# Query scale folded into the norm, and the query halves dealt anew between VectorE, ScalarE and GpSimd

## Chip, cores, metric

One Trainium2 chip (trn2), eight cores, the same program on each; the batch of 64 entries is dealt out eight to a core, and nothing is exchanged between cores. The metric is the device time of the slowest core in microseconds.

## What is computed

Gated cross-attention of 256 queries on 120 context rows (16 heads of 16), then a mixture of 16 experts, two for each token. Sizes: x (64, 256, 256), context (64, 120, 256).

```python
def xattn(k, q, v, mask, Wk, bk, Wq, bq, Wv, bv, Wo, bo):       # k and v are the context, q the normed x
    kp, qp, vp = heads(k @ Wk + bk), heads(q @ Wq + bq), heads(v @ Wv + bv)
    att = einsum('bhqd,bhkd->bhqk', qp, kp) / sqrt(hd)
    att = softmax(where(causal & mask, att, -1e9))
    return merge(einsum('bhqk,bhkd->bhqd', att, vp)) @ Wo + bo

def reference(...):
    x = x + tanh(g_xattn) * xattn(ctx, layernorm(x), ctx, mask, ...)
    x = x + tanh(g_ffn) * ffn(layernorm(x))    # router, top 2 of 16, capacity 32 a expert and entry, silu gate
    return x
```

## The kernel before

A core works on its eight entries b = 0 to 7 in eight steps of attention, then on the experts in two groups of four entries. Each engine has its program written out by hand, in `step(b)`; there is no planner, and each wait is on a counter that the named step of another engine raises. So the order in each `step` is the order of the engine's queue.

The steps overlap three entries. In step b TensorE makes the maxima and scores of entry b, turns the heads of b - 1 back and projects them (`attend`), and turns and projects the inputs of b + 1 (`turn_inputs` L1153, `project_kv` L1170, `project_q` L1177). VectorE and GpSimd meanwhile norm the input of b + 2: `moments_in`, on GpSimd `scale_in` (veps, then rstd by pow with exponent -0.5), then `norm_in` writes `xn`.

High accuracy comes from pairs of halves. A value is rounded to the fast type fp32r (the high half), and the remainder, a subtraction, is the low half. That holds for `xnT` (ScalarE high L499, VectorE low L760), for the context `cT` (ScalarE high L495, GpSimd low in `low_context` L367), for keys (`kcat`) and for queries (`qcat`, four copies of each head: high, low, high, low).

Queries in the kernel before: VectorE adds the bias to both tiles of 128 tokens (`bias_q`, L789, `qf`). The factor 1/4 and the mask of empty rows are in `qscale`, one number per token, made in `rows` (L744, L746). ScalarE scales and rounds the high half of tile 0 (`split_q`, L511), VectorE that of tile 1 (L796), and VectorE makes both low halves with four scalar_tensor_tensor (L804). TensorE turns them in four quarters `qT0a qT0b qT1a qT1b` (L1204), and ScalarE casts each out of PSUM into `qT` (L545). TensorE's maxima of the next step read tile 0 first.

GpSimd in step b: `allowed(b+2)` (mask times causal, L340 to L343), `scale_out(b-1)` (L381, L383, the second norm's scale), `scale_in(b+2)` (L360, L362), then behind `xn(b+2)` `with_bias(b+1)` (`xb`, L375), in steps 2 to 5 `low_half(b-2)` (`xl`, L388, the experts' input), `mask_rows(b+2)` (L352, L354) and `low_context(b+2)` (L367). `project_kv` of step b + 1 waits for the last of these and for `xnT`'s low half. Three places of VectorE matter besides: `norm_again(b-1)` (`xn2`, L722), `choose_first(0)` at the end of step 5 (L853 to L862) and `choose_second(0)` at the end of step 6 (L868 to L880), the router's choice for the first group, whose result `oh2` TensorE's `rank(0)` (L1336) reads behind the first maxima of step 7. ScalarE takes the exponentials between the two.

DMA: x, mask and context of entry b + 2 are issued by ScalarE's queue in step b (`load`), x behind `xb(b)`, the context behind the low half of the entry before; weights come on SyncE's queue.

Of the kernel before, what the change touches and what calls it, by code (L numbers as in the profile page):

```python
# [34 lines left out]
P = 128  # L35
# [13 lines left out]
EPS = 1e-5  # L49
SLOTS = E * CAP  # L50
# [21 lines left out]
def build(nc, x, ctx_in, mask, g_x, g_f, Wk, bk, Wq, bq, Wv, bv, Wo, bo, w_r, w_fc, w_gate, w_proj,  # L72
          c_ident, c_upper, c_causal, c_iota, c_first, c_shift, out):
    st = ExitStack()
    with st:
# [142 lines left out]
        gps_a = steps("gps_a", "veps rstd")  # L218
# [4 lines left out]
        dve_a = steps("dve_a", "xn xl kf klo qf qhi1 qlo0 qlo1")  # L223
# [4 lines left out]
        act_a = steps("act_a", "xnT khi qhi0 kTa qT0a qT0b qT1a qT1b")  # L228
# [103 lines left out]
        def _(gp):  # L332
# [24 lines left out]
            def scale_in(b):  # L357

                gp.wait_ge(dve_n.sem, dve_n.upto("aggr", b))
                nc.gpsimd.tensor_tensor(veps[:, :], mv[:, :, 1], epst[:, :], ALU.add).then_inc(gps_a.sem, 1)  # L360
                gp.wait_ge(gps_a.sem, gps_a.upto("veps", b))
                nc.gpsimd.tensor_tensor(rstd[:, :], veps[:, :], power[:, :], ALU.pow).then_inc(gps_a.sem, 1)  # L362
# [47 lines left out]
            def step(b):  # L410
# [5 lines left out]
                if nxt2 and b == 1:  # L416
                    allowed(b + 2)
                if nxt2:
# [6 lines left out]
                if nxt2:  # L425
                    mask_rows(b + 2)
                    low_context(b + 2)
# [14 lines left out]
            gp.wait_ge(dve_a.sem, dve_a.upto("qlo1", 0))  # L442
# [29 lines left out]
        def _(act):  # L472
# [34 lines left out]
            def split_q(b):  # L507
                act.wait_ge(dve_a.sem, dve_a.upto("qf", b))
                if b == 0:
                    act.wait_ge(dve_r.sem, dve_r.upto("row", 0))  # L510
                nc.scalar.activation(qcat[:, 0, :, 0:4:2, :], qf[:, 0, :].rearrange("p (h d) -> p h d", h=H)  # L511
                                     .unsqueeze(2).broadcast_to([P, H, 2, HD]), ACT.Copy,
                                     scale=qscale[:, b % 2, 0:1]).then_inc(act_a.sem, 1)

# [27 lines left out]
            def turn_q(b, t):  # L542
                for f in range(2):
# [73 lines left out]
            def step(b):  # L617
# [21 lines left out]
                if nxt:  # L639
                    split_q(b + 1)  # L640
# [35 lines left out]
            split_q(0)  # L676
# [29 lines left out]
        def _(dve):  # L706
# [78 lines left out]
            def bias_q(b):  # L785
                if b == 0:
                    dve.wait_ge(bq_in, 16)
                dve.wait_ge(pe_a.sem, pe_a.upto("q", b))
                V.tensor_tensor(qf[:, :, :], ps["in"][1][:, :].rearrange("p (t c) -> p t c", t=TT),  # L789
                                bqb[:, :].unsqueeze(1).broadcast_to([P, TT, C]), ALU.add).then_inc(dve_a.sem, 1)  # L790

            def split_q(b):
                dve.wait_ge(dve_r.sem, dve_r.upto("row", b))
                scale = qscale[:, b % 2, 1:2]
                dve.wait_ge(dve_a.sem, dve_a.upto("qf", b))
                V.tensor_scalar(qcat[:, 1, :, 0:4:2, :], heads(qf[:, 1, :]).unsqueeze(2).broadcast_to([P, H, 2, HD]),  # L796
                                scale, None, ALU.mult).then_inc(dve_a.sem, 1)
                for t in range(TT):
                    if t:
                        dve.wait_ge(dve_a.sem, dve_a.upto("qhi1", b))  # L800
                    else:
                        dve.wait_ge(act_a.sem, act_a.upto("qhi0", b))
                    for r in (1, 3):
                        ins = V.scalar_tensor_tensor(qcat[:, t, :, r, :], heads(qf[:, t, :]), qscale[:, b % 2, t:t + 1],  # L804
                                                     qcat[:, t, :, 0, :], ALU.mult, ALU.subtract)
                    ins.then_inc(dve_a.sem, 1)
# [204 lines left out]
            def step(b):  # L1011
# [24 lines left out]
                if nxt:  # L1036
                    bias_q(b + 1)
                if nxt2:
# [3 lines left out]
                if nxt:  # L1042
                    split_q(b + 1)
# [525 lines left out]
```

## Time and profile before

| | us |
|---|---|
| median of 3 runs (lowest, highest) | 265.76 (264.5, 269.08) |
| the profiled execution's own time | 263.29 |
| its span on the slowest core, core 2 (all cores: 255.7 to 261.5) | 261.5 |
| TensorE busy | 235.2 (90%) |
| VectorE busy | 193.8 (74%) |
| ScalarE busy | 144.6 (55%) |
| GpSimd busy | 95.5 (37%) |

TensorE's first maxima of steps 0 to 7 start at 18.38, 39.99, 59.34, 78.24, 97.28, 117.97, 136.77 and 156.41 us; step 4 also holds the router's product for the first group. Attention ends near 173.8, and the experts take the rest.

PE is TensorE and PEld its weight loads, DVE VectorE, ACT ScalarE, POOL GpSimd, SP SyncE. Times in the trace count from the first instruction of the core. A row that merges several instructions of one line gives their common stretch. Idle time in brackets names who ended it.

### The profile page before, as it was taken

To read this page: it belongs to the slowest core of one execution; us is meant where nothing else is said; L and a number is where in the kernel's file an instruction comes from. 1 tells how busy PE (TensorE), PEld (TensorE's weight loads), DVE (VectorE), ACT (ScalarE), POOL (GpSimd) and SP (SyncE) were. 2 spreads that over 40 slices of the span, in tenths; PEclk is the share of its full clock that TensorE was granted. 3 is DMA by queue.
4 is the path that set the end of the run, shared out by engine and by line. 5 is a ranking of instruction groups with operands and counts; after the bars stand their busy time and mean duration, and the time that the engine had idled before them with its cause. 6 is when DMAs were issued, how large, how long until landed. Compare 5 with 4: busy or idle time off the path is not lost. (4 is left out here: it accounts for less than half of the span.)

```text
span 261.5 us, 5302 instructions; the slowest of 8 cores (255.7 to 261.5 us)
## 1 busy us (share of the span) xinstructions
PE 235.2 (90%) x2018; PEld 194.1 (74%) x2018; DVE 193.8 (74%) x471; ACT 144.6 (55%) x291; POOL 95.5 (37%) x143
## 2 busy tenths in 40 slices
PE   8777699999998998999998997999999898998793
PEld 2555578968977978968977976778988466994682
DVE  1287678887977978967999898355678894663965
ACT  2363297597597597587596595374234442234510
POOL 5266435125237146127135200100133085575320
PEclk9999999999999999999999999799999999999999
DMA  6891357623523723002000000000000471324435
GB/s 127 132 187 45 56 153 152 174 84 64 147 97 64 176 68 67 0 3 64 0 4 0 3 0 3 0 0 3 0 3 1 132 193 43 120 80 111 152 103 201
DMA packets 24824, 19.65 MB, mean 75 GB/s; under 512 B 4192, under 2 KB 24032, under 8 KB 24800
## 3 DMA queue, kind: packets, MB, share of 16 engines
q1 hardware_dynamic: 18896, 13.42, 20.2%
q10 hardware_dynamic: 4944, 3.28, 6.2%
q0 software_dynamic: 960, 2.62, 3.9%
q8 instruction: 16, 0.26, 0.4%
q14 instruction: 8, 0.07, 0.1%
HBM read 14.60 MB, written 4.72 MB: 74 GB/s over the span
## 5 line engine op out<-in xcount | busy, mean ns | idle before, releaser
L381 POOL TENSOR_TENSOR veps<-mv,epst 128x2 f32<-128x2 f32 x8 | 1.6, 197 | 68.2 <-DVE mv L717 68.2
L754 DVE TENSOR_REDUCE shiftq<-ps_score 128x4 fp32r<-128x480 f32 x32 | 19.5, 650 | 6.9 <-PE ps_score L1231 6.8
L532 ACT ACTIVATE work<-ps_score 120x512 f32<-120x512 f32 x32 | 17.6, 612 | 6.6 <-PE ps_score L1258 6.6
L754 DVE TENSOR_REDUCE shiftq<-ps_max 128x4 fp32r<-128x480 f32 x32 | 19.5, 651 | 1.1 <-PE ps_max L1231 1.1
L1409 PE MATMUL ps_out<-wp,hid 128*32 128x256 f32 x256 | 16.3, 383 | 2.9 <-DVE kcat L979 1.5
L1204 PEld LDWEIGHTS ps_in<-ident_r,qcat 128*128 128x128 f32 x128 | 12.1, 140 | 7.9 <-DVE qcat L804 3.6
L1257 PE MATMUL ps_score<-qT,kbd 128*120 128x256 f32 x64 | 16.4, 288 | 1.8 <-ACT shiftT L518 1.8
L545 ACT CAST qT<-ps_in 128x512 fp32r<-128x512 f32 x32 | 17.4, 605 | 0.9 <-PE ps_in L1204 0.9
L532 ACT ACTIVATE work<-ps_max 120x512 f32<-120x512 f32 x32 | 17.7, 627 | 0.0
L1294 PE MATMUL ps_out<-back_rows,turn_rows 128*128 128x256 f32 x64 | 16.8, 410 | 0.2 <-ACT turn_rows L555 0.2
L1271 PE MATMUL ps_out<-work,vext 120*32 120x256 f32 x256 | 16.9, 384 | 0.0
L1257 PE MATMUL ps_max<-qT,kbd 128*120 128x256 f32 x64 | 16.6, 293 | 0.0
L1204 PE MATMUL ps_in<-ident_r,qcat 128*128 128x128 f32 x128 | 14.4, 254 | 1.8 <-DVE qcat L804 1.4
L1258 PE MATMUL ps_max<-shiftT,shift 128*120 128x256 f32 x64 | 16.0, 281 | 0.0
L1258 PE MATMUL ps_score<-shiftT,shift 128*120 128x256 f32 x64 | 15.8, 281 | 0.0
L1170 PE MATMUL ps_in<-wkv,cT 128*120 128x512 f32 x42 | 11.5, 409 | 4.7 <-POOL cT L367 2.9
L518 ACT CAST shiftT<-ps_max 128x256 fp32r<-128x256 f32 x16 | 5.2, 376 | 17.7 <-PE ps_max L1241 17.7
L1409 PEld LDWEIGHTS ps_out<-wp,hid 128*32 128x32 f32 x256 | 7.5, 109 | 9.8 <-DVE hid L965 2.2
L1294 PEld LDWEIGHTS ps_out<-back_rows,turn_rows 128*128 128x128 f32 x64 | 12.5, 204 | 2.1 <-ACT turn_rows L555 0.4
L804 DVE SCALAR_TENSOR_TENSOR qcat<-rows_qy,qscale,qcat 128x256 fp32r<-128x256 f32 x32 | 13.5, 484 | 0.1
L1231 PE MATMUL ps_max<-kbd,qT 128*128 128x240 f32 x64 | 13.3, 324 | 0.0
L1231 PE MATMUL ps_score<-kbd,qT 128*128 128x240 f32 x64 | 13.3, 324 | 0.0
(223 smaller groups left out, 699.8 us busy)
## 6 DMA issues: line engine op xcount, KB each, us to landing
wg<-in_L_ffn_w_gate SPq DMA_DIRECT2D x4, 512.0 KB, 5.4
wf<-in_L_ffn_w_fc SPq DMA_DIRECT2D x4, 512.0 KB, 7.2
wp<-in_L_ffn_w_proj SPq DMA_DIRECT2D x4, 512.0 KB, 8.4
xin<-in_x ACTq DMA_DIRECT2D x6, 256.0 KB, 2.9
out<-x SPq DMA_DIRECT2D x5, 256.0 KB
outputs<-staged SPq DMA_DIRECT2D x2, 512.0 KB, 3.8
out<-x ACTq DMA_DIRECT2D x3, 256.0 KB
in_rows<-in_ctx ACTq DMA_DIRECT2D x6, 120.0 KB, 3.7
```

The costliest lines, as they stand in the source:

```text
L532: nc.scalar.activation(pT[0:S2, 2 * u:2 * u + 2, :], score_banks[u % 4][0:S2, :] .rearrange("p (h t) -> p h t", h=2), ACT.Exp).then_inc(ac ...
L545: nc.scalar.copy(qT[:, 4 * f:4 * f + 4, t * P:(t + 1) * P], ps["in"][f][:, :].rearrange("p (g t) -> p g t", g=4)).then_inc(act_a.sem, 1)
L754: V.tensor_reduce(shiftq[:, s, t, quad // 2, 4 * (quad % 2):4 * (quad % 2) + 4], score_banks[u % 4][:, 0:4 * SP2].rearrange("p (h k) -> p ...
L804: ins = V.scalar_tensor_tensor(qcat[:, t, :, r, :], heads(qf[:, t, :]), qscale[:, b % 2, t:t + 1], qcat[:, t, :, 0, :], ALU.mult, ALU.subt ...
L1170: ins = mm(ps["in"][0][0:S2, :], cT[:, x, c, :], wkv[:, w, c, :], start=n == 0, stop=n == len(pairs) - 1)
L1204: ins = tr(ps["in"][f][:, g * P:(g + 1) * P].bitcast(F32R), flat(qcat[:, t])[:, (4 * f + g) * P:(4 * f + g + 1) * P], ident_r[:, :])
L1231: ins = mm(bank[:, p * 2 * SP2:(p + 1) * 2 * SP2], qT[:, g, t * P:(t + 1) * P], kbd[:, HP * g:HP * (g + 1), :].rearrange("p h k -> p (h k) ...
L1257: mm(dst, kbd[:, h, 0:S2], qT[:, u, :], start=True, stop=False)
L1258: ins = mm(dst, shift[:, h % MH, :], shiftT[:, h // MH, :], start=False, stop=True)
L1271: ins = mm(bank[32 * j:32 * (j + 1), (g % 2) * T:(g % 2 + 1) * T], vext[:, b % 2, 4 * g + j, :], pT[0:S2, 4 * g + j, :], start=True, stop= ...
L1294: ins = mm(ps["out"][1][:, t * C:(t + 1) * C], yT[:, c, t * P:(t + 1) * P], wo[:, c, :], start=c == 0, stop=c == CC - 1)
L1409: ins = mm(ps["out"][f][j * CAP:(j + 1) * CAP, (q % 2) * C:(q % 2 + 1) * C], hid[:, e, b * CAP:(b + 1) * CAP], wp[:, e, :], start=True, st ...
```

## The change

`qscale` leaves the split of the queries. From entry 2 on GpSimd multiplies rstd by it (one more 128x2 instruction, so `xn`, and with it the product, is already scaled), and `bias_q` adds bias times scale to the product, one instruction for each tile. For entries 0 and 1 the norm isn't scaled: there `bias_q` first makes bias times scale in `y` and then product times scale plus `y`. The high halves of both tiles are plain copies on VectorE (`high_queries`), ahead of `rows` and `norm_again`. The low halves are two subtractions on GpSimd (`low_queries`), behind `xn2(b-1)` and ahead of `scale_in(b+2)`; for entry 0 they are VectorE's. The cast of the last quarter `qT1b` goes from ScalarE to VectorE, behind `norm_in` and ahead of `choose_first` and `choose_second`. On GpSimd `low_context(b+2)` goes ahead of `mask_rows(b+2)`. TensorE waits for the same data under new names.

```diff
...
+FIRST = 2
...
-        gps_a = steps("gps_a", "veps rstd")
+        gps_a = steps("gps_a", "veps pow rstd")
...
-        dve_a = steps("dve_a", "xn xl kf klo qf qhi1 qlo0 qlo1")
+        dve_a = steps("dve_a", "xn xl kf klo sb qf0 qf1 qhi0 qhi1")
+        dve_h = steps("dve_h", "qT1b")
+        dve_q, gps_q = steps("dve_q", "qlo0 qlo1"), steps("gps_q", "qlo0 qlo1")
...
-        act_a = steps("act_a", "xnT khi qhi0 kTa qT0a qT0b qT1a qT1b")
+        act_a = steps("act_a", "xnT khi kTa qT0a qT0b qT1a")
...
-                nc.gpsimd.tensor_tensor(rstd[:, :], veps[:, :], power[:, :], ALU.pow).then_inc(gps_a.sem, 1)
+                nc.gpsimd.tensor_tensor(rstd[:, :], veps[:, :], power[:, :], ALU.pow).then_inc(gps_a.sem, 2 if b < FIRST else 1)
+                if b >= FIRST:
+                    gp.wait_ge(dve_r.sem, dve_r.upto("row", b))
+                    gp.wait_ge(gps_a.sem, gps_a.upto("pow", b))
+                    nc.gpsimd.tensor_tensor(rstd[:, :], rstd[:, :], qscale[:, b % 2], ALU.mult).then_inc(gps_a.sem, 1)
+
+            def low_queries(b):
+
+                for t in range(TT):
+                    gp.wait_ge(dve_a.sem, dve_a.upto(f"qhi{t}", b))
+                    nc.gpsimd.tensor_tensor(qcat[:, t, :, 1:4:2, :], qf[:, t, :].rearrange("p (h d) -> p h d", h=H).unsqueeze(2)
+                                            .broadcast_to([P, H, 2, HD]), qcat[:, t, :, 0:4:2, :], ALU.subtract).then_inc(gps_q.sem, 1)
...
             def low_context(b):
...
                 if nxt2 and b == 1:
...
+                if nxt:
+                    if prev:
+                        gp.wait_ge(dve_d.sem, dve_d.upto("xn2", b - 1))
+                    low_queries(b + 1)
                 if nxt2:
                     scale_in(b + 2)
...
                 if nxt2:
+                    low_context(b + 2)
                     mask_rows(b + 2)
-                    low_context(b + 2)
...
             mask_rows(0)
...
-            gp.wait_ge(dve_a.sem, dve_a.upto("qlo1", 0))
+            gp.wait_ge(dve_q.sem, dve_q.upto("qlo1"))
...
             scale_in(1)
...
-            def split_q(b):
-                act.wait_ge(dve_a.sem, dve_a.upto("qf", b))
-                if b == 0:
-                    act.wait_ge(dve_r.sem, dve_r.upto("row", 0))
-                nc.scalar.activation(qcat[:, 0, :, 0:4:2, :], qf[:, 0, :].rearrange("p (h d) -> p h d", h=H)
-                                     .unsqueeze(2).broadcast_to([P, H, 2, HD]), ACT.Copy,
-                                     scale=qscale[:, b % 2, 0:1]).then_inc(act_a.sem, 1)
-
             def shifts(b):
...
             def turn_q(b, t):
-                for f in range(2):
+                for f in range(2 - t):
...
                 if cur:
...
-                if nxt:
-                    split_q(b + 1)
                 if cur:
...
-            split_q(0)
...
             turn_k(0)
...
             def bias_q(b):
+                dve.wait_ge(dve_r.sem, dve_r.upto("row", b))
...
+                if b < FIRST:
+                    for t in range(TT):
+                        ins = V.tensor_scalar(y[:, t, :], bqb[:, :], qscale[:, b % 2, t:t + 1], None, ALU.mult)
+                    ins.then_inc(dve_a.sem, 1)
+                    dve.wait_ge(dve_a.sem, dve_a.upto("sb", b))
...
-                V.tensor_tensor(qf[:, :, :], ps["in"][1][:, :].rearrange("p (t c) -> p t c", t=TT),
-                                bqb[:, :].unsqueeze(1).broadcast_to([P, TT, C]), ALU.add).then_inc(dve_a.sem, 1)
-
-            def split_q(b):
-                dve.wait_ge(dve_r.sem, dve_r.upto("row", b))
-                scale = qscale[:, b % 2, 1:2]
-                dve.wait_ge(dve_a.sem, dve_a.upto("qf", b))
-                V.tensor_scalar(qcat[:, 1, :, 0:4:2, :], heads(qf[:, 1, :]).unsqueeze(2).broadcast_to([P, H, 2, HD]),
-                                scale, None, ALU.mult).then_inc(dve_a.sem, 1)
-                for t in range(TT):
-                    if t:
-                        dve.wait_ge(dve_a.sem, dve_a.upto("qhi1", b))
+                for t in range(TT):
+                    product, scale = ps["in"][1][:, t * C:(t + 1) * C], qscale[:, b % 2, t:t + 1]
+                    if b < FIRST:
+                        V.scalar_tensor_tensor(qf[:, t, :], product, scale, y[:, t, :], ALU.mult, ALU.add).then_inc(dve_a.sem, 1)
                     else:
-                        dve.wait_ge(act_a.sem, act_a.upto("qhi0", b))
-                    for r in (1, 3):
-                        ins = V.scalar_tensor_tensor(qcat[:, t, :, r, :], heads(qf[:, t, :]), qscale[:, b % 2, t:t + 1],
-                                                     qcat[:, t, :, 0, :], ALU.mult, ALU.subtract)
-                    ins.then_inc(dve_a.sem, 1)
+                        V.scalar_tensor_tensor(qf[:, t, :], bqb[:, :], scale, product, ALU.mult, ALU.add).then_inc(dve_a.sem, 2 - t)
+
+            def high_queries(b):
+                for t in range(TT):
+                    dve.wait_ge(dve_a.sem, dve_a.upto(f"qf{t}", b))
+                    V.tensor_copy(qcat[:, t, :, 0:4:2, :], heads(qf[:, t, :]).unsqueeze(2).broadcast_to([P, H, 2, HD])
+                                  ).then_inc(dve_a.sem, 1)
+
+            def turn_q(b):
+                dve.wait_ge(pe_a.sem, pe_a.upto("qT1b", b))
+                V.tensor_copy(qT[:, 4:8, P:2 * P], ps["in"][1][:, :].rearrange("p (g t) -> p g t", g=4)).then_inc(dve_h.sem, 1)
+
+            def low_queries():
+
+                for t in range(TT):
+                    dve.wait_ge(dve_a.sem, dve_a.upto(f"qhi{t}", 0))
+                    V.tensor_tensor(qcat[:, t, :, 1:4:2, :], heads(qf[:, t, :]).unsqueeze(2).broadcast_to([P, H, 2, HD]),
+                                    qcat[:, t, :, 0:4:2, :], ALU.subtract).then_inc(dve_q.sem, 1)
...
             def turn_k(b):
...
                 if nxt:
...
+                    high_queries(b + 1)
                 if nxt2:
                     rows(b + 2)
                 if prev and cur:
                     norm_again(b - 1)
-                if nxt:
-                    split_q(b + 1)
                 if nxt2:
                     moments_in(b + 2)
...
                 if nxt2:
                     norm_in(b + 2)
+                if nxt:
+                    turn_q(b + 1)
...
             rows(0)
...
-            split_q(0)
+            high_queries(0)
+            low_queries()
...
             turn_k(0)
+            turn_q(0)
             moments_in(1)
             norm_in(1)
...
             def turn_q(b, t):
-                pe.wait_ge(dve_a.sem, dve_a.upto(f"qlo{t}", b))
+                if b:
+                    pe.wait_ge(gps_q.sem, gps_q.upto(f"qlo{t}", b - 1))
+                else:
+                    pe.wait_ge(dve_q.sem, dve_q.upto(f"qlo{t}"))
...
-                        pe.wait_ge(act_a.sem, act_a.upto(f"qT{t}b", b))
+                        pe.wait_ge(act_a.sem, act_a.upto(("qT0b", "qT1a")[t], b))
+                    if u == 4:
+                        pe.wait_ge(dve_h.sem, dve_h.upto("qT1b", b))
...
-                    pe.wait_ge(act_a.sem, act_a.upto("qT1b", LAST))
+                    pe.wait_ge(dve_h.sem, dve_h.upto("qT1b", LAST))
...
-                                pe.wait_ge(act_a.sem, act_a.upto(f"qT1{'ab'[c]}", LAST))
+                                pe.wait_ge(act_a.sem, act_a.upto("qT1a", LAST))
+                                pe.wait_ge(dve_h.sem, dve_h.upto("qT1b", LAST))
...
```

## Rows read from the trace of the kernel before

**Rows 1.** busy time of each engine in stretches: step 3 and step 6

```profile
core 2: us, PE busy (x) PEld busy (x) DVE busy (x) ACT busy (x) POOL busy (x), PEclk, DMA share, GB/s
78.24:97.28 19.04, 18.33 (x161) 15.97 (x160) 16.06 (x41) 14.28 (x31) 7.83 (x14) 1.00 0.43 106
...
136.77:156.41 19.64, 18.44 (x161) 16.03 (x161) 18.53 (x42) 14.18 (x31) 6.25 (x9) 1.00 0.00 1
```

**Rows 2.** timeline of TensorE: start us, us, instruction, idle before and releaser

```profile
82.16 1.66 PE L1170 MATMUL ps_in<-wkv,cT 128*120 128x512 f32 x6 [0.71 <-POOL cT L367]
83.66 0.61 PE L1231 MATMUL ps_score<-kbd,qT 128*128 128x240 f32 x4
...
141.19 1.63 PE L1170 MATMUL ps_in<-wkv,cT 128*120 128x512 f32 x6 [1.20 <-DVE xnT L760]
```

**Rows 3.** waits by engine and line: us in total, times, longest us

```profile
PE ps_in L1170 <- POOL cT L367: 2.9, 5, 0.7
```

**Rows 4.** timeline of GpSimd (POOL), end of step 2 and step 3

```profile
75.30 0.20 POOL L360 TENSOR_TENSOR veps<-mv,epst 128x2 f32<-128x2 f32 x1 [3.85 <-DVE mv L717]
75.58 0.69 POOL L362 TENSOR_TENSOR rstd<-veps,power 128x2 f32<-128x2 f32 x1
...
78.54 1.28 POOL L388 TENSOR_TENSOR xl<-xn,xh 128x512 fp32r<-128x512 f32 x1
79.78 0.59 POOL L352 TENSOR_TENSOR maskneg<-back_rows,anyk 128x240 bf16<-128x240 f32 x1
...
81.41 0.69 POOL L367 TENSOR_TENSOR cT<-in_rows,cT 128x240 fp32r<-128x240 f32 x1
```

**Rows 5.** timeline of VectorE (DVE) in step 3 and behind it

```profile
80.37 0.69 DVE L760 TENSOR_TENSOR xnT<-ps_in,xnT 128x512 fp32r<-128x512 f32 x1 [0.27 <-ACT xnT L499]
...
83.86 0.42 DVE L770 TENSOR_TENSOR in_rows<-ps_in,biases 120x256 f32<-120x256 f32 x1 [0.63 <-PE ps_in L1170]
...
90.60 0.74 DVE L722 TENSOR_SCALAR xn<-x,mv,rstd 128x256 f32<-128x256 f32 x2
...
91.65 1.67 DVE L804 SCALAR_TENSOR_TENSOR qcat<-rows_qy,qscale,qcat 128x256 fp32r<-128x256 f32 x4
...
97.92 1.22 DVE L754 TENSOR_REDUCE shiftq<-ps_score 128x4 fp32r<-128x480 f32 x2 [1.67 <-PE ps_score L1231]
```

**Rows 6.** groups of instructions by form: count, busy us, mean ns, idle before

```profile
L394 POOL TENSOR_TENSOR xn<-xn,pk 128x512 f32<-128x512 f32 x4 | 4.1, 1056 | 0.0
...
L796 DVE TENSOR_SCALAR qcat<-rows_qy,qscale 128x512 fp32r<-128x512 f32 x8 | 4.0, 495 | 0.1
```

**Rows 7.** timelines of VectorE and TensorE at the start

```profile
13.66 0.17 DVE L746 TENSOR_SCALAR qscale<-anyk 128x2 f32<-128x2 f32 x1
...
15.22 1.81 DVE L804 SCALAR_TENSOR_TENSOR qcat<-rows_qy,qscale,qcat 128x256 fp32r<-128x256 f32 x4
...
18.30 0.75 DVE L712 BATCH_NORM_STATS2 stat<-xin 128x6 f32<-128x256 f32 x2
...
20.72 0.73 DVE L722 TENSOR_SCALAR turn_rows<-xin,mv,rstd 128x256 f32<-128x256 f32 x2 [1.38 <-issue]
...
17.60 0.94 PE L1204 MATMUL ps_in<-ident_r,qcat 128*128 128x128 f32 x8 [0.43 <-ACT qT L545]
```

**Rows 8.** timelines of VectorE and TensorE around steps 6 and 7

```profile
135.94 1.30 DVE L855 TENSOR_TENSOR glog<-glog,gm 128x128 f32<-128x128 f32 x1
...
154.64 0.29 DVE L868 SCALAR_TENSOR_TENSOR p<-oh,prob 128x128 f32<-128x128 bf16 x1
...
156.26 0.29 DVE L879 TENSOR_TENSOR oh<-eq,wm 128x128 bf16<-128x128 f32 x1
...
157.59 0.22 PE L1336 MATMUL ps_in<-oh,upper 128*128 128x64 bf16 x2
```

**Rows 9.** timeline of TensorE in step 7

```profile
161.65 0.66 PE L1287 MATMUL ps_out<-ident,rows_qy 128*128 128x128 f32 x4 [1.38 <-DVE rows_qy L822]
```

**Rows 10.** busy times and granted clock (PEclk) of the stretch behind it

```profile
162.98:166.58 3.60, 3.60 (x11) 2.79 (x11) 0.86 (x2) 0.00 (x0) 0.00 (x0) 0.53 0.00 0
```

## The prediction

> **What bounds the kernel now.** I first read the page's busy shares, then the busy time of each engine step by step, then each engine's timeline over one step, and last the two ends of the attention part. Steps are those of the loop over the entries; S is the time since TensorE's first maxima of a step. TensorE is busy in 18.33 of the 19.04 us of a middle step, and its chain is nearly without holes [rows 1]. The hole that repeats is ahead of `project_kv` (L1170): 0.71 us idle, released by GpSimd's `cT`. Rows of TensorE that follow each other without a wait overlap by 0.16 us (82.16 + 1.66 = 83.82, the next starts at 83.66), so the hole costs 0.71 + 0.16 = 0.87 us [rows 2]. In steps 1 to 5 together these five idle times are 2.9 us [rows 3], with 5 x 0.16 they cost 3.7. In step 6 the same product waits 1.20 us, but for VectorE's `xnT` [rows 2]. So perfect steps 1 to 6 could give at most 3.7 + 1.4 = 5.1 us.
>
> Why `cT` is late is seen on GpSimd: `xb`, `xl`, then three mask instructions (79.78 to 81.41, 1.63 us), and only then `cT`, ending at 82.10, when TensorE starts [rows 4].
>
> **The gain: context ahead of the masks.** Moved up, `cT` starts 1.63 us earlier if all else stays. TensorE could start the product 0.87 us earlier, at S + 3.05, and what it also needs, the low half of `xnT` on VectorE, ends at 81.06, S + 2.8 [rows 5]. The masks are wanted a step later and cost nothing. VectorE would follow: it sat idle 0.63 us ahead of the key bias, which waits for the product [rows 5]. So 0.87 us of a middle step is there to take.
>
> **What GpSimd now does before that.** `low_queries` puts two 128x512 subtractions behind `xn2` of the entry before and ahead of `scale_in`. The chain is then low queries, veps, pow, the new mult, norm on VectorE, `xb`, `xl`, `cT`. The nearest rows for one subtraction are 1.06 us (L394, one operand repeated over an inner axis, as here [rows 6]) and 1.28 (L388, none [rows 4]); I take 1.06 for its like form and keep 1.3. veps takes 0.28 us to the next start, pow 0.69, the mult 0.28 (128x2 as veps), the norm 0.8, `xb` and `xl` 1.25 each from start to start, `cT` 0.7 [rows 4, 5]. Sum: 2.1 + 0.3 + 0.7 + 0.3 + 0.8 + 2.5 + 0.7 = 7.4 us; with 1.3 us a piece 7.9.
>
> Ahead of it lies VectorE. The product at 82.16 led to `xn2`'s end at 91.34, 9.2 us later [rows 2, 5]. Of this the idle 0.63 us may go. The bias, one instruction of 128x512 out of PSUM (0.69 us for L760 of that form), becomes two 128x256 scalar_tensor_tensor; four in L804 took 1.67 us, so two take 0.84: +0.2 [rows 5]. The two high copies now come ahead of `xn2`, 128x512 from memory to memory; L796, of that form, took 0.49 us, so at most 1.0, and less where they overlap: +0.85 [rows 6]. That makes 9.65 us, or 10.3 if the idle time stays. The loop from product to product is 17.0 to 18.2 us, and 18.7 with the dearest subtractions. TensorE alone needs 19.04 - 0.87 = 18.17. The two are about equal: GpSimd's spare time is used up. I take 0.7 us of gain in each of steps 3 and 4, whose chain holds `xl` (0.3 at the dear end), and the whole hole in steps 1, 2 and 5, which is 3.7 - 2 x 0.87 = 1.96 us. Gain 3.4 us, at least 2.5, at most 3.7.
>
> Everything else in a middle step costs nothing as long as its cover holds. The first low query is done 1.1 us behind `xn2`, while TensorE turns queries about 2 us behind it. ScalarE loses `split_q` and one cast, but TensorE did not wait for it, so there is no gain. The fourth cast of turned queries goes to VectorE (0.69 us, as L760 of the same size out of PSUM) into an idle time of 1.67 us ahead of the maxima [rows 5]. It can only begin when TensorE has turned the last quarter, at S + 0.2 of the next step, and ends at S + 0.9, 0.2 us later than the maxima could begin; but ScalarE's `xnT`, which VectorE waits for next, comes at S + 2.1 [rows 5], so this is hidden too. The ends of steps 5 and 6 have no such cover, see below.
>
> GpSimd and VectorE hold each other up: the 128x128 subtraction at 135.94 took 1.30 us, beside GpSimd's work, where one at 156.26 took 0.29 [rows 8]. The Trainium skill, "SBUF — State Buffer", section "Who interferes with whom", says that an instruction of VectorE with two SBUF inputs, or one in a two-port mode such as a copy, and one of GpSimd block each other for the whole instruction. By it the first high copy would also wait for the end of `scale_out`'s pow, some 0.3 us, which would leave 0.4 us of gain in steps 3 and 4.
>
> **Cost one, the start.** VectorE now casts the last quarter of entry 0's queries ahead of `moments_in(1)`. Before, the low queries ran from 15.22 to 17.03, the moments began at 18.30 and the norm at 20.72 [rows 7]. After, counted from the mask scale's end at 13.83: bias times scale 0.7, product plus bias 0.84, high 0.9, low 1.3 (two of 0.69 overlapping a little), so low half 0 is done at 17.0 where it was at 16.1, and TensorE's turns and ScalarE's casts move by 0.8. TensorE ended the last quarter at 17.60 + 0.94 = 18.5, now 19.3; VectorE's cast ends at 20.0, and the moments start at 20.1, 1.8 us late. Moments 1.0, then GpSimd's veps and pow 1.0, put the norm at 22.2: 1.5 us late. Behind it stand TensorE's turn of entry 1 and GpSimd's low weights, context, masks and `xb(0)`, which ScalarE's loads wait for; I find no slack there. +1.5 us (0.8 if only the first shift counts).
>
> **Cost two, the end of step 5.** `choose_first(0)` filled VectorE's idle time before the maxima of step 6, whose start is 136.77 [rows 1, 8]. Now the cast, which cannot begin before 136.9, stands ahead of it. In S of step 6: cast to 0.9, the maximum to 1.2, the subtraction held by `xl` to 2.3, the next held by `cT` to 3.1, two more of 0.3 to 3.7, two maxima to 4.9, `xnT`'s low half to 5.55. The product of step 6 began at 141.19, S + 4.42 [rows 2]. Cost 5.55 - 4.42 = 1.1 us, and this step has no gain.
>
> **Cost three, the end of step 6.** `choose_second(0)` began at 154.64 and had `oh2` at 156.55; step 7 starts at 156.41 and TensorE's `rank(0)` at 157.59, S + 1.18 [rows 1, 8]. Now it begins at S + 0.9, its 1.9 us end at S + 2.8, and rank starts at S + 2.85: +1.7 us. Nothing in step 7 takes this back, as the maxima behind it need both engines. If TensorE's later work had slack, costs two and three would be half: 0.5 and 0.8.
>
> **Sum.** -3.4 + 1.5 + 1.1 + 1.7 = +0.9 us. The profiled execution took 263.29 us, a span of 261.5 and 1.8 around it; it becomes 264.2. The median of the runs shown is 265.76, 2.5 above the profiled one, so 266.7 in its terms.
>
> **Rivals.**
> Clean gain: the costs lie beside other work. -3.4 us and none to half of the costs (0, or 0.8 + 0.5 + 0.8 = 2.1) is 262.4 to 264.5. For it speaks that only single waits at the ends are touched; against it, that the cast stands ahead of the selection in VectorE's order and cannot start earlier. Chance 0.22.
> Slower, through the clock. Here TensorE idled 1.38 us ahead of 161.65, and the granted clock over 162.98 to 166.58 was 0.53, nearly the 1.2 GHz level: about 3.4 of its 3.6 us at half rate, so 1.6 us lost [rows 9, 10]. New idle times of about 2 us arise in steps 0, 6 and 7. If each brings such a stretch, the time is 265.76 + 0.9 + 4.8 = 271.5; below three it isn't over 2%. Against it: the wait of 1.20 us in step 6 brought no fall, that step's clock is 1.00 [rows 1, 2]. Chance 0.13.
> GpSimd becomes the bound. If a strided low half takes 1.8 us, the loop is 19 us, steps 3 and 4 gain nothing, and the norm of the next entry comes late: 1.96 gained of 3.4, so +0.9 + 1.4 = +2.3, 268.1. L394 and L388 speak against 1.8 [rows 4, 6]. Chance 0.14.
> All holes close, also step 6's, and step 7's clock stays up: -5.1 - 1.6 = -6.7, 259.1. It would need the selection to be free. Chance 0.06.
> My forecast keeps 0.45.
>
> **Numbers.** A difference under about 2%, 5.3 us, can't be told from none here. The forecast, the clean gain and the GpSimd case lie within it (0.81, of which I give 0.03 to either side for the runs' scatter), the last rival is faster, the clock slower: faster 0.09, same 0.75, slower 0.16. The range takes the clean gain at its low end and two stretches at the low clock at its high end (266.7 + 3.2, and 0.6 for scatter): 262.0 to 270.5.
>
> **What would show it.** The gain: no idle time ahead of L1170 in steps 1, 2 and 5, under 0.4 us in 3 and 4, middle steps of 18.2 to 18.5 us. The start: the norm of entry 1 begins at 22.2. Cost two: the product of step 6 begins over 5 us after the step does. Cost three: rank starts some 2.8 us into step 7. The forecast is wrong if middle steps are as long as before (GpSimd's piece is dearer), or if start and step 7 are as short as before (the cover was there). Mean clocks under 0.98 on most cores would speak for the clock rival.

## The result, and the profile after

The changed kernel took 267.14 us in the median of four runs (266.42 to 268.79), the kernel before 265.13 in the runs beside it: a ratio of 1.014, 95% interval 1.009 to 1.019. That is +3.6 us by the ratio, where +0.9 was forecast; the ratio leaves out executions in the slower state, in which the cores of one die show a lower clock, and the medians of all executions lie 2.0 us apart. The profiled execution took 266.42 us.

| | before | after |
|---|---|---|
| span, slowest core (all cores) | 261.5 (255.7 to 261.5) | 264.6 (256.7 to 264.6) |
| TensorE busy | 235.2 (90%) | 239.4 (90%) |
| VectorE busy | 193.8 (74%) | 192.0 (73%) |
| ScalarE busy | 144.6 (55%) | 136.1 (51%) |
| GpSimd busy | 95.5 (37%) | 117.1 (44%) |

The busy totals hide what happened. Cut at TensorE's first maxima, the trace gives each step's length. On core 5, whose experts took the same time in both (85.04 and 84.86 us, where other cores lost to waits for the staged transfers and to low clock there), the steps were:

| core 5, us | before | after | difference |
|---|---|---|---|
| up to step 0 | 16.74 | 17.43 | +0.69 |
| step 0 | 21.65 | 22.01 | +0.36 |
| steps 1 to 5 | 19.45, 18.94, 19.05, 20.66, 18.78 | 19.14, 18.07, 18.06, 19.38, 18.34 | -3.89 |
| step 6 | 19.68 | 22.11 | +2.43 |
| step 7, to the first dispatch | 15.71 | 17.28 | +1.57 |
| experts | 85.04 | 84.86 | -0.18 |
| span | 255.7 | 256.7 | +1.0 |

The gain was there in full; the ends took it, and step 6 took more than forecast. Over the eight cores the first dispatch starts at 171.8 us before and 173.5 after (medians). The span of the slowest core, core 2, grew by 3.1 us: up to the dispatch it is 0.7 earlier (173.76, 173.09), through a start 1.36 earlier, and its experts took 91.53 us for 87.73, two stretches at low clock among them. The expert part was 83.4 to 93.3 us over the cores of all profiled executions, whatever the kernel; whether the change has a share in it stays open.

These are the busy times of steps 3 and 6 on core 2, and of a stretch inside step 6 (columns as in [rows 1]):

```profile
76.31:94.39 18.08, 18.08 (x161) 15.99 (x161) 15.46 (x40) 13.22 (x29) 10.99 (x17) 1.00 0.43 111
132.11:154.32 22.21, 19.64 (x160) 17.39 (x159) 16.32 (x36) 13.29 (x29) 10.01 (x11) 0.92 0.00 1
138.50:142.50 4.00, 4.00 (x19) 3.68 (x18) 3.22 (x9) 2.25 (x4) 0.00 (x0) 0.57 0.00 0
```

In step 3 TensorE is busy in all 18.08 us, where it was in 18.33 of 19.04 [rows 1]. Step 6 has a granted clock of 0.92 where it was 1.00: the third row holds a stretch at the 1.2 GHz level, which begins at 138 to 142 us on each of the eight cores, and on none before.

The context's low half (`cT`) on GpSimd now comes first, and TensorE's product follows without idle time, against [rows 4] and [rows 2]:

```profile
71.42 2.54 POOL L375 TENSOR_TENSOR qcat<-rows_qy,qcat 128x512 fp32r<-128x512 f32 x2 [1.21 <-DVE xn L729]
73.91 0.20 POOL L363 TENSOR_TENSOR veps<-mv,epst 128x2 f32<-128x2 f32 x1
74.19 0.69 POOL L365 TENSOR_TENSOR rstd<-veps,power 128x2 f32<-128x2 f32 x1
75.02 0.19 POOL L369 TENSOR_TENSOR rstd<-rstd,qscale 128x2 f32<-128x2 f32 x1
76.12 1.32 POOL L389 TENSOR_TENSOR xb<-xin,biases 128x512 f32<-128x512 f32 x1 [0.91 <-DVE turn_rows L729]
77.38 1.30 POOL L402 TENSOR_TENSOR xl<-xn,xh 128x512 fp32r<-128x512 f32 x1
78.62 0.73 POOL L381 TENSOR_TENSOR cT<-in_rows,cT 128x240 fp32r<-128x240 f32 x1
79.28 0.61 POOL L355 TENSOR_TENSOR maskneg<-back_rows,anyk 128x240 bf16<-128x240 f32 x1
```

```profile
79.40 1.67 PE L1191 MATMUL ps_in<-wkv,cT 128*120 128x512 f32 x6
...
137.89 1.93 PE L1191 MATMUL ps_in<-wkv,cT 128*120 128x512 f32 x6 [2.57 <-DVE xnT L767]
...
157.09 0.23 PE L1362 MATMUL ps_in<-oh,upper 128*128 128x64 bf16 x2 [1.72 <-DVE oh L897]
161.15 0.66 PE L1313 MATMUL ps_out<-ident,rows_qy 128*128 128x128 f32 x4 [1.38 <-DVE rows_qy L840]
```

With S the start of a step, at TensorE's first maxima, the product starts at S + 3.09 in step 3 (79.40 - 76.31), and at 3.05 to 3.10 in steps 1 to 5 on every core. In step 6 it starts at S + 5.78 (S + 4.42 before, [rows 2]). `rank` starts at S + 2.77 of step 7 (154.32). The waits of the core add this up, against [rows 3]:

```profile
PE ps_in L1191 <- DVE xnT L767: 3.2, 2, 2.6
```

VectorE around the start of step 6 (132.11), against [rows 8]:

```profile
131.15 0.74 DVE L729 TENSOR_SCALAR turn_rows<-xin,mv,rstd 128x256 f32<-128x256 f32 x2 [1.14 <-issue]
132.31 0.69 DVE L817 CAST qT<-ps_in 128x512 fp32r<-128x512 f32 x1 [0.42 <-PE ps_in L1228]
132.92 0.28 DVE L871 TENSOR_REDUCE gm<-glog 128x8 f32<-128x128 f32 x1
133.23 1.43 DVE L873 TENSOR_TENSOR glog<-glog,gm 128x128 f32<-128x128 f32 x1
134.69 0.67 DVE L875 SCALAR_TENSOR_TENSOR eq<-glog,first 128x128 f32<-128x128 f32 x1
135.40 0.29 DVE L878 TENSOR_REDUCE wm<-eq 128x8 f32<-128x128 f32 x1
135.72 0.29 DVE L880 TENSOR_TENSOR oh<-eq,wm 128x128 bf16<-128x128 f32 x1
135.93 1.22 DVE L761 TENSOR_REDUCE shiftq<-ps_score 128x4 fp32r<-128x480 f32 x2
137.06 0.68 DVE L767 TENSOR_TENSOR xnT<-ps_in,xnT 128x512 fp32r<-128x512 f32 x1
```

The choice of the first expert group stands between the cast and `xnT`, and the norm of entry 7 ends 0.2 us before the step instead of 1.1 before it (before, then after, with the low queries on GpSimd that its scale waits for):

```profile
134.97 0.74 DVE L722 TENSOR_SCALAR turn_rows<-xin,mv,rstd 128x256 f32<-128x256 f32 x2
```

```profile
127.25 2.55 POOL L375 TENSOR_TENSOR qcat<-rows_qy,qcat 128x512 fp32r<-128x512 f32 x2 [1.23 <-DVE xn L729]
```

And VectorE at the start, against [rows 7]:

```profile
11.12 0.17 DVE L753 TENSOR_SCALAR qscale<-anyk 128x2 f32<-128x2 f32 x1
...
15.85 0.66 DVE L830 CAST kbd<-ps_score 64x480 fp32r<-64x480 f32 x1
17.26 0.69 DVE L817 CAST qT<-ps_in 128x512 fp32r<-128x512 f32 x1 [0.76 <-PE ps_in L1228]
17.87 0.74 DVE L719 BATCH_NORM_STATS2 stat<-xin 128x6 f32<-128x256 f32 x2
...
20.10 0.74 DVE L729 TENSOR_SCALAR turn_rows<-xin,mv,rstd 128x256 f32<-128x256 f32 x2 [1.21 <-issue]
```

The transfers of the mask land at other times on each core, so the start is counted from the mask scale: to the norm of entry 1 it was 20.72 - 13.66 = 7.06 us and is 8.98.

### The profile page after: what moved, and what is told of

It reads as the page before. It is cut to its first block and busy times, and to the rows that moved or that the text cites. A ratio compares the mean times of both kernels' runs of the same rounds, so it can differ in the third digit from the quotient of the medians.

```text
span 264.6 us, 5317 instructions; the slowest of 8 cores (256.7 to 264.6 us)
## 1 busy us (share of the span) xinstructions
PE 239.4 (90%) x2018; PEld 197.6 (75%) x2018; DVE 192.0 (73%) x469; ACT 136.1 (51%) x275; POOL 117.1 (44%) x163
## 3 DMA queue, kind: packets, MB, share of 16 engines
q1 hardware_dynamic: 18896, 13.42, 19.8%
## 5 line engine op out<-in xcount | busy, mean ns | idle before, releaser
L1436 PE MATMUL ps_out<-wp,hid 128*32 128x256 f32 x256 | 19.2, 435 | 3.0 <-DVE kcat L997 1.7
L375 POOL TENSOR_TENSOR qcat<-rows_qy,qcat 128x512 fp32r<-128x512 f32 x14 | 17.9, 1298 | 7.5 <-DVE xn L729 7.1
L761 DVE TENSOR_REDUCE shiftq<-ps_max 128x4 fp32r<-128x480 f32 x32 | 19.5, 650 | 1.8 <-PE ps_max L1257 1.8
L761 DVE TENSOR_REDUCE shiftq<-ps_score 128x4 fp32r<-128x480 f32 x32 | 19.4, 648 | 0.0
L1436 PEld LDWEIGHTS ps_out<-wp,hid 128*32 128x32 f32 x256 | 8.5, 119 | 11.2 <-issue 3.6
L1283 PE MATMUL ps_max<-qT,kbd 128*120 128x256 f32 x64 | 15.9, 282 | 0.0
L555 ACT CAST qT<-ps_in 128x512 fp32r<-128x512 f32 x24 | 13.4, 594 | 3.3 <-PE ps_in L1228 3.3
L1257 PE MATMUL ps_score<-kbd,qT 128*128 128x240 f32 x64 | 14.8, 349 | 0.0
L1198 PE MATMUL ps_in<-wq,xnT 128*128 128x256 f32 x84 | 13.6, 300 | 0.0
```

Source lines behind the costliest of these rows:

```text
L375: nc.gpsimd.tensor_tensor(qcat[:, t, :, 1:4:2, :], qf[:, t, :].rearrange("p (h d) -> p h d", h=H).unsqueeze(2) .broadcast_to([P, H, 2, HD] ...
L761: V.tensor_reduce(shiftq[:, s, t, quad // 2, 4 * (quad % 2):4 * (quad % 2) + 4], score_banks[u % 4][:, 0:4 * SP2].rearrange("p (h k) -> p ...
L1198: ins = mm(ps["in"][1][:, t * C:(t + 1) * C], xnT[:, x, c, t * P:(t + 1) * P], wq[:, w, c, :], start=n == 0, stop=n == len(pairs) - 1)
L1257: ins = mm(bank[:, p * 2 * SP2:(p + 1) * 2 * SP2], qT[:, g, t * P:(t + 1) * P], kbd[:, HP * g:HP * (g + 1), :].rearrange("p h k -> p (h k) ...
L1283: mm(dst, kbd[:, h, 0:S2], qT[:, u, :], start=True, stop=False)
L1436: ins = mm(ps["out"][f][j * CAP:(j + 1) * CAP, (q % 2) * C:(q % 2 + 1) * C], hid[:, e, b * CAP:(b + 1) * CAP], wp[:, e, :], start=True, st ...
```

## The experiments

In what follows the length of a step is the one that cores without a fall of the clock in it share, and each ratio is to the kernel before, measured beside the run.

**One part alone: only the order on GpSimd.**

```diff
 # the kernel before, GpSimd's step
-                    mask_rows(b + 2)
                     low_context(b + 2)
+                    mask_rows(b + 2)
```

> The kernel before with one edit: the context's low half goes ahead of the mask rows on GpSimd. Theory: the holes ahead of L1170 came from this order alone; GpSimd there has no low queries, so the context is ready early, the product starts at S + 3.05 in steps 1 to 5, middle steps take 18.1 us, step 6 and 7 stay at 19.6 and 15.7 (17.3 on a core whose clock falls there), and the time drops by 3.7 us, to about 261.4 where before has 265.1 (ratio 0.986). Rival: the shorter middle steps of the changed kernel came from the work taken off ScalarE and VectorE; then middle steps stay at 19.0 and the ratio is 1.00.

Measured 262.69 us, ratio 0.996 [0.991, 1.001]. Middle steps 18.33, product at S + 3.06, step 6 19.7, step 7 15.7. So the two swapped lines take 0.71 us off a middle step, not the 0.9 expected, and 2.5 us off steps 1 to 5 together (96.35 to 93.85 on core 0). The ratio falls short of the 0.986 expected and doesn't tell the whole from no gain; the steps do show one. The changed kernel's 18.07 has another 0.26 from somewhere else, and its step 4 another 0.60 (19.99 and 19.39).

**That part undone.** The changed kernel with the same two lines swapped back.

> The changed kernel with the order on GpSimd put back: mask rows ahead of the context's low half. Theory: with the low queries in front GpSimd has no spare time, so the context comes 1.7 us later; the product waits about 0.5 us in step 2, 1.6 in steps 3 and 4, 0.6 in step 5 and not in step 1: +4.3 us over the changed kernel, 271.4. Rival (relief of ScalarE and VectorE made the gain): middle steps stay at 18.1 us and the time at 267.1.

Measured 269.98 us, ratio 1.025 [1.015, 1.036]; steps 2 to 5 are 0.4, 1.45, 1.45 and 0.2 us longer than in the changed kernel (0.5, 1.6, 1.6 and 0.6 expected), and the product of steps 3 and 4 starts at S + 4.66. TensorE's product and GpSimd's chain, step 3, core 5:

```profile
85.10 1.65 PE L1191 MATMUL ps_in<-wkv,cT 128*120 128x512 f32 x6 [1.47 <-POOL cT L381]
```

```profile
82.70 0.61 POOL L355 TENSOR_TENSOR maskneg<-back_rows,anyk 128x240 bf16<-128x240 f32 x1
...
84.34 0.71 POOL L381 TENSOR_TENSOR cT<-in_rows,cT 128x240 fp32r<-128x240 f32 x1
```

The rest of the change costs steps 3 and 4 on its own, since GpSimd's chain got longer (1.47 us idle here, 0.71 before). This also gives the loop through GpSimd: with the masks in it a step is 19.52 us, the masks take 1.64 (82.70 to 84.34), so by this estimate it is 17.9 without them, just under TensorE's 18.06.

**The cast behind the choice.** VectorE's cast of the last turned quarter moved behind `choose_first` and `choose_second`.

> The changed kernel with VectorE's cast of the last quarter moved behind the router's choices at the ends of steps 5 and 6. Theory for step 7: the whole loss of 1.6 us is the choice waiting behind the cast; here the choice is done before step 7 starts, the cast ends at S + 0.9, and rank starts at about S + 1.2: -1.6 us. Step 6: the choice can start only when the norm of entry 7 is done, which GpSimd's low queries made late (0.2 us before the step where it was 1.1), and its subtractions are held by xb and xl again: the product of step 6 still starts near S + 5.8 and the clock still falls at about 139 us. In all 265.5 us. Rival: the cast alone made step 6 late too; then its product starts at S + 4.5, the clock stays up, and the time is 263.

Measured 266.5 us, ratio 1.011 [1.001, 1.022]. Step 7 went from 17.3 to 15.72, so cost three is the cast's place, all of it. Step 6 stayed at 22.3 with a fall of the clock, and 20.86 on the one core without: its product came at S + 5.87, no earlier than in the changed kernel, so here the cast's place isn't what counts. That core, 7, idled as long as the seven that had a fall (2.63 to 2.69 us):

```profile
140.92 1.64 PE L1191 MATMUL ps_in<-wkv,cT 128*120 128x512 f32 x6 [2.66 <-DVE xnT L767]
```

**The cast back on ScalarE.**

> The changed kernel with the fourth cast back on ScalarE everywhere. Theory: VectorE is free of it at the start, in step 6 and in step 7. Start to the norm of entry 1: 1.0 us earlier; step 6: product at S + 5.2 instead of 5.75; step 7: 1.6 us shorter; middle steps stay at 18.1 us, as ScalarE was never what TensorE waited for: -3.1 us, 264.0, and one or two us less again if the clock does not fall in step 6. Rival: ScalarE needs the relief to keep the 18.1 us steps; then they are 18.7 and the time is that of the changed kernel.

Measured 263.36 us, ratio 0.999 [0.993, 1.005]. Step 0 fell from 22.0 to 21.2, step 7 to 15.64, step 5 from 18.34 to 18.06, the middle steps stayed at 18.06: the cast on VectorE bought nothing there. Step 1 got longer on five cores, 19.6 to 19.7 for 19.14; why stays open. The product of step 6 still started at S + 5.27, where the kernel before has S + 4.42. Of the 1.35 us that the change put it off, the cast is thus 0.5; the other 0.85 is the norm of entry 7, which the choice follows and which ends 0.2 us before the step (133.22 on core 2) here too:

```profile
132.25 0.74 DVE L728 TENSOR_SCALAR turn_rows<-xin,mv,rstd 128x256 f32<-128x256 f32 x2 [1.12 <-issue]
```

This run also prices the clock, as four cores had a fall in step 6 and four had none. Step 6 on core 2 and on core 7:

```profile
133.22:154.93 21.71, 19.65 (x160) 17.38 (x159) 17.80 (x40) 13.79 (x30) 9.61 (x11) 0.92 0.01 1
```

```profile
131.00:151.29 20.29, 18.20 (x161) 15.95 (x159) 17.78 (x39) 13.69 (x30) 9.96 (x11) 1.00 0.00 1
```

The same work, the same idle time ahead of the product (2.06 and 2.08 us), and 1.42 us between them.

**The choice in three pieces, in the changed kernel.** VectorE idled behind the norm of entry 6 and ahead of that of entry 7; the router's logits are there a step earlier.

```diff
+                if b == GB + 1:
+                    earliest(0)              # the multiply with the order
                 if nxt2:
                     norm_in(b + 2)
+                if b == GB:
+                    choose_first(0)          # maximum and difference only
                 if nxt:
                     turn_q(b + 1)
...
                 if b == GB + 1:
-                    choose_first(0)
+                    earliest_chosen(0)       # second maximum and comparison
```

> The changed kernel with the choice of the first expert group cut in three pieces: maximum and difference (1.7 us) behind the norm of entry 6, where VectorE idles 1.9 us ahead of its first score maximum; the multiply with the order (1.3 us) ahead of the norm of entry 7, where it idles 1.1 us; the last two (0.6 us) where all five stood. Theory (late cast, late norm and choice add up on VectorE ahead of the low half of entry 7): 3.0 us leave that chain, the key/value product of step 6 moves from 5.75 us to 3.1 to 4.0 us after the step's start, the fall of the clock on all eight cores at 138 to 142 us goes away, and step 6 falls from 22.1 to 18.4 to 19.3 us; the whole falls by about 3 us to 264. Rival (GpSimd's low queries alone hold the norm of entry 7, and with it the product): the product stays later than 5 us and step 6 stays above 21.5.

Measured 263.82 us, ratio 1.003 [1.000, 1.007]. Step 6 fell from 22.1 to 19.38 on all cores, no core had a fall in it, and the product started at S + 4.4, later than the 3.1 to 4.0 expected:

```profile
137.26 1.60 PE L1201 MATMUL ps_in<-wkv,cT 128*120 128x512 f32 x6 [1.16 <-DVE xnT L767]
```

An idle time of 1.16 us brought no fall, as 1.20 had not before [rows 2]. The rival falls: GpSimd's low queries alone don't hold the product beyond 5 us. The cast holds it from 3.3 to 4.4, as the next run shows.

**The same, with the cast on ScalarE.**

> The changed kernel with the fourth cast back on ScalarE (263.4 us in its own run) and the choice in the same three pieces. Theory: with neither cast nor choice ahead of it, the product of step 6 begins 3.1 to 3.4 us into the step (5.27 without the pieces), step 6 takes 18.1 to 18.6 us (20.3 without a fall of the clock, 21.7 with one) and no core has a fall there; steps 0 to 7 sum to about 149 us against 153.4 before, the whole 260 to 261.5 us. Rival as above: product later than 4.5 us, whole 263.

Measured 261.01 us, ratio 0.990 [0.983, 0.997]. Step 6 18.26, product at S + 3.3, step 7 15.66.

**The same pieces in the kernel before**, with the new order alone.

> The kernel before with the context's low half ahead of the mask rows (262.7 us in its own run) and the choice in the same three pieces, no query work moved. Theory: the product of step 6 moves from 4.48 us to 3.1 to 3.7 us after the step's start and step 6 falls from 19.7 to 18.4 to 19.0 us; the rest is unchanged (middle steps 18.33), the whole 261.4 to 262. If the rival held (only GpSimd's low queries delay that product) it had no reason to be late here at 4.48 and nothing would move.

Measured 261.62 us, ratio 0.989 [0.982, 0.996]. The product of step 6 came at S + 3.06 and step 6 fell from 19.7 to 18.3. So the swap and the pieces without any of the query work are worth as much as with it (0.989 and 0.990). Its middle steps of 18.33 show where the 0.26 us go. ScalarE, then TensorE of this kernel in step 3 (75.10 to 93.43) on core 5:

```profile
86.32 0.72 ACT L511 ACTIVATE qcat<-rows_qy,qscale 128x512 fp32r<-128x512 f32 x1
86.93 1.09 ACT L532 ACTIVATE work<-ps_max 120x512 f32<-120x512 f32 x2
...
89.79 0.65 ACT L559 COPY hid<-ps_in 128x512 f32<-128x512 f32 x1
```

```profile
87.38 0.28 PE L1268 MATMUL ps_score<-shiftT,shift 128*120 128x256 f32 x1
87.58 0.38 PE L1267 MATMUL ps_max<-qT,kbd 128*120 128x256 f32 x1
87.79 0.28 PE L1268 MATMUL ps_max<-shiftT,shift 128*120 128x256 f32 x1
```

ScalarE works without a gap from its first exponential (85.34) to the casts of turned queries, 0.61 us of it the scaled high copy (86.32 to 86.93). TensorE's products of the scores start 0.12 us apart elsewhere, here 0.20 and 0.21: together 0.17 us late, and there the program waits for an exponential to free the PSUM bank.

**That copy moved behind the exponentials.**

> The kernel before with the context's low half ahead of the mask rows, and ScalarE's scaled high copy of the queries behind its last exponentials instead of between them. It asks where the 0.26 us went by which the middle steps of the changed kernel (18.07) are shorter than those of the reordering alone (18.33). If the high copy held back the exponentials that TensorE waits for, the middle steps fall to 18.07 here too (whole -1.3 us). If it is ScalarE's total work of a step, or the queries' own chain, nothing moves or the steps get longer, since VectorE's low queries wait for this copy (18.3 to 19).

Measured 263.16 us, ratio 0.992 [0.987, 0.998]; middle steps 18.33 as without the move, step 6 20.0. Its place is not the point; left open were ScalarE's total, or the low halves that left VectorE.

**The copy moved to VectorE**, on top of the order and the pieces; GpSimd gets nothing.

```diff
-            def split_q(b):                  # ScalarE, first half, between its exponentials
-                nc.scalar.activation(qcat[:, 0, :, 0:4:2, :], ..., ACT.Copy, scale=qscale[:, b % 2, 0:1])
...
+                for t in range(TT):          # VectorE, both halves
+                    V.tensor_scalar(qcat[:, t, :, 0:4:2, :], ..., qscale[:, b % 2, t:t + 1], None, ALU.mult)
```

> The kernel before with the context's low half ahead of the mask rows and the choice in three pieces (the version that gave 0.989), and ScalarE's scaled high copy of the queries moved to VectorE (0.48 us there by the other token half's copy), the low halves left on VectorE. Theory: the 0.26 us a middle step is ScalarE's load between its first exponential and its last cast of turned queries, 0.61 us of it this copy, so that middle steps fall from 18.33 to 18.06 without any work on GpSimd; step 0 gains up to 0.5 us by the longer chain on VectorE at the start; the whole falls by 0.8 to 1.3 us to about 260.6. Rival (the 0.26 us came from the low halves leaving VectorE): middle steps stay at 18.33 or rise.

Measured 259.07 us, ratio 0.975 [0.971, 0.980]: the lowest ratio of all versions, and faster than both kernels (0.8 to 1.3 us were expected of the move, from 261.6). Middle steps 18.06 (step 2 18.44, why stays open), step 4 19.4, step 6 18.4. Steps 0 to 7 sum to about 1.3 us less than in the version of order and pieces; the ratios (0.989 and 0.975) differ by more. The profile of that version has a low clock in step 7 on four cores, this one's on one; whether that is the rest stays open. On core 5:

```profile
69.33 0.88 DVE L785 TENSOR_SCALAR qcat<-rows_qy,qscale 128x512 fp32r<-128x512 f32 x2
70.12 1.67 DVE L790 SCALAR_TENSOR_TENSOR qcat<-rows_qy,qscale,qcat 128x256 fp32r<-128x256 f32 x4
```

TensorE's products that came 0.20 and 0.21 us apart are 0.11 and 0.12 apart here. The 0.26 us are thus ScalarE's total between first exponential and last cast. The rival falls: VectorE is busier here than in any other version (196.8 us).

**The low halves back on VectorE**, in the changed kernel with cast on ScalarE and pieces.

> The changed kernel with the fourth cast on ScalarE and the choice in three pieces (0.990 in its own run), and the low halves of the queries back on VectorE in its new form (two subtractions in place of GpSimd's two of 1.30 us; 0.66 us each by VectorE's nearest row), behind the norm of the attention output. Theory: VectorE idles 1.1 us ahead of the norm of the next entry only because GpSimd's low queries hold back the scale, so it has room for 1.3 us; middle steps stay at 18.06, step 6 stays at 18.26 or falls to 18.1, step 1 falls from 19.5 to about 19.1: no difference of the whole beyond 0.5 us. Rival (the move to GpSimd is what shortened the middle steps): 18.33 or more.

Measured 261.26 us, ratio 0.986 [0.980, 0.993], beside 0.990 with them on GpSimd; the intervals overlap. Middle steps 18.06 both ways. VectorE, core 5:

```profile
70.92 1.29 DVE L807 TENSOR_TENSOR qcat<-rows_qy,qcat 128x512 fp32r<-128x512 f32 x2
...
74.64 0.73 DVE L717 TENSOR_SCALAR turn_rows<-xin,mv,rstd 128x256 f32<-128x256 f32 x2 [0.27 <-issue]
```

Two take 1.29 us here, and 2.54 on GpSimd. Step 1 was 19.1 to 19.5 us (about 19.1 expected) beside 19.2 to 19.8. The 1.1 us that VectorE idled ahead of the norm in the changed kernel was a wait for GpSimd's scale, held back by those 2.54 us.

## Why the prediction was right, and where not

**The direction held, the sum was 2.7 us short.** The time lies in the range and within 2%, by the outline given: one gain in the middle, three costs at the ends. Step 6 cost 1.3 us more than forecast, but that alone isn't the 2.7: on core 5 the gain was 0.5 larger and the start 0.45 cheaper (+1.05 for +1.5), and its span grew by 1.0, the forecast's size, with errors that offset each other. Over the cores the first dispatch came 1.7 us later. The rest lies in the moment at which each core starts and in the experts, and stays open.

**The gain.** Forecast 3.4; core 5 shows 3.9, the cores 3.1 to 3.9. The size came right in part by luck. The holes closed in every step, 3 and 4 too, but the swap alone gives 0.71 us there and not 0.87 (a step of 18.33, not 18.17), 2.5 us in steps 1 to 5. The other 0.9 came from ScalarE, which I had at nothing. GpSimd's subtraction took 1.30 us, my dear end, for the 1.06 I chose. I had called L394 of [rows 6] alike in form, but it repeats an operand over the innermost axis and the low queries over a middle one; L388 ([rows 4]), alike in size and output type, was right. The "18.7" for the loop with the dearest subtractions doesn't follow from my terms, which give 10.3 + 7.9 = 18.2 at most and 17.6 at least; it is 17.9, and 0.2 us of slack remain. "ScalarE loses `split_q` and one cast, but TensorE did not wait for it, so there is no gain" failed: it gives 0.26 us a middle step, as the copy's move to VectorE showed. Once the hole ahead of the product closes, ScalarE's unbroken chain is the next bound, and [rows 1], where ScalarE is busy in 14.28 of 19.04 us, can't tell that. The hole of step 1 was core 2's and core 5's; on the six others the product already came at S + 3.06, and on five of these the change made step 1 0.2 to 0.5 us longer.

**The start.** Forecast +1.5, by the norm of entry 1. From the mask scale to that norm the change added 1.9 us on core 2, and from the scale to step 1 1.65 there (39.99 - 13.66 before, 39.10 - 11.12 after) and 1.1 on core 5. With the cast on ScalarE the way to the norm took 7.9 us on core 2: the cast is 1.1 of the 1.9, the longer query chain 0.8.

**Step 6.** The term that was mis-sized: forecast +1.1, measured +2.4. The order (cast, then choice, then `xnT`) is the one in the trace, and the product came at S + 5.75 for the S + 5.55 forecast. But the cast is not the whole cause: with it on ScalarE the product still came at S + 5.27. I had GpSimd's low queries cost nothing beyond steps 3 and 4; here they put the norm of entry 7, and with it the choice, 0.85 us later. What failed besides was "Cost 5.55 - 4.42 = 1.1 us": the idle time of 2.57 us it made was followed on all eight cores by 3.4 us at half the clock, some 1.4 us more by the two cores above. Without the fall the step would cost about 22.11 - 1.42 - 19.68 = 1.0 us by that estimate; the one core without a fall in the version with the cast behind the choice shows 1.2. That is the forecast's size.

I had the fall in the clock rival alone, at a chance of 0.13, as one of three stretches. In step 0 the granted clock was below full on all eight cores, on five before, but only one core's step was lengthened by it (23.4 us), four before (22.8 to 23.6). Step 7 had a fall on core 2 in both kernels and on core 3 in this one. "Against it: the wait of 1.20 us in step 6 brought no fall" was true of 1.20 and no evidence on 2.57. Over all versions, by the idle time ahead of the product of step 6: no fall came behind 1.16 to 1.55 us, one on four cores of eight behind 2.04 to 2.09, on all eight behind 2.36 to 2.57, and on seven of eight behind 2.63 to 2.69. The length of the idle time doesn't decide alone: the 1.38 us of step 7, the same on every core of every version, went with a fall in that step on none to four cores of eight. On core 2 the clock fell at 139.0 us, 1.1 us behind the end of the wait (137.89), when TensorE was working again. The Trainium skill, "TensorE: Matmul & The Clock Gate", section "What's actually happening", has the clock follow how busy TensorE has lately been; the trace agrees.

**Step 7.** Forecast +1.7, measured +1.57, `rank` at S + 2.77 for 2.85; undone in full by moving the cast.

**The rivals.** Clean gain fell: all three costs were on the path. GpSimd as the bound fell: at 1.30 us a piece steps 3 and 4 gained all; but with the masks ahead it is true, 1.47 us idle. "All holes close, also step 6's" did not come by this change, and did by the pieces.

## What to carry to other kernels

Ask of every moved instruction what follows it in its engine's order at the two ends of the loop, not only in the middle: here a cast that was free in the middle steps stood ahead of once-only work in two, and cost more than it brought. Work moved to an engine that had spare time can also delay what that engine hands on: GpSimd's low queries did so for the norm, by 0.85 us, in a step where the forecast had counted nothing for them. Once-only work (a choice, a router) belongs in idle times that recur, cut to fit them: this took 1.4 us off step 6, or 2.7 where it also spared a fall of the clock. And read an engine's chain between two events rather than its busy share: ScalarE, busy in 14.3 of 19.0 us, had no slack in the 8 us that counted.

## What was not expected of the hardware

The contention that was feared for VectorE showed on GpSimd. VectorE's high copies took 0.42 us each in the median of sixteen and 0.48 at most; the `pow` of GpSimd beside them, 128x2 and 701 ns in the mean before, took this long:

```profile
L397 POOL TENSOR_TENSOR rstd<-veps,power 128x2 f32<-128x2 f32 x8 | 8.1, 1010 | 0.6
```

The six beside the copies took 1.11 to 1.12 us, the two without them 0.70. With the same copies beside it most took 0.78 us in the version with the cast on ScalarE; why stays open. VectorE had no idle time behind it, so it cost nothing. The Trainium skill's rule weighed ahead of the run ("SBUF — State Buffer", section "Who interferes with whom") lets the one that issues first go through and blocks the other. The trace agrees that the two hold each other up, but not on who pays: the `pow` had started first (at 124.90 us, the copies at 125.22 and 125.56), and it paid.

VectorE's 128x128 instructions took 0.29 us alone and up to 1.43 us beside GpSimd's 128x512 work (L873 above, beside `xb` and `xl`). Moving them moved the hold-up and did not take it away. In the version of order and pieces the multiply with the order was free of it, and the last comparison, 0.29 us before, had it:

```profile
130.71 0.29 DVE L859 SCALAR_TENSOR_TENSOR eq<-glog,first 128x128 f32<-128x128 f32 x1
...
131.88 1.32 DVE L866 TENSOR_TENSOR oh<-eq,wm 128x128 bf16<-128x128 f32 x1
```

The five took 3.4 us in one place in the kernel before and 3.5 us in pieces; what the pieces won is only that 1.6 of them lie in an idle time of the step before.
